# Graph attention on one core: seven of the twelve operations that finish a head are done on GpSimd instead of VectorE

## The edit

Of the twelve operations that finish a head, VectorE keeps the two sums and the three tiny ones (128x4: is the denominator zero, add, reciprocal). GpSimd does the two scalings and the join between them, and afterwards the division, the share of rows without edges, their sum and the addition of x. VectorE's sums stand at steps 2 and 3 of the next head and the tiny ones at steps 13 to 15. The buffers te, tf, lone and den stay single, so the sums of the next head wait until GpSimd has written the rows of this one.

```diff
@@ -422,12 +422,16 @@
         neg_done = m.sem("ga_neg_done")
         mask_used = m.sem("ga_mask_used")
         sums_read = m.sem("ga_sums_read")
-        steps = m.sem("ga_steps")
+        pool_steps = m.sem("ga_pool_steps")
+        joined = m.sem("ga_joined")
+        lone_done = m.sem("ga_lone_done")
+        den_done = m.sem("ga_den_done")
+        root_done = m.sem("ga_root_done")
+        rows_done = m.sem("ga_rows_done")
         stored = m.sem("ga_stored")
         block = ctx.enter_context(nc.Block())
-        TAIL = 12
-        COUNTED = TAIL - 1
-        TAIL_AT = NP2 - TAIL
+        POOLED = 5
+        TAIL_AT = 2
 
         @block.gpsimd
         def _(pool):
@@ -435,12 +439,40 @@
             pool.dma_start(identb[:], io["ident"]).then_inc(cast_in, 16)
             for q in range(4):
                 pool.dma_start(nat[:, q], io["adj"][0:CH, q * QJ:(q + 1) * QJ].rearrange("(t p) j -> p t j", p=P)).then_inc(adj_in[q], 16)
-            with pool.Fori(1, NC) as c:
+
+            def finish(c, h):
+
+                def by(f):
+                    return spread(f[:, bass.ds(c * TPC, TPC), h], 2, DA)
+                cols, done = slice(h * D, (h + 1) * D), c * (H * POOLED) + h * POOLED
+                pool.wait_ge(sums_read, c * (2 * H) + 2 * h + 2)
+                pool.tensor_tensor(te[:], te[:], by(keep.e1), ALU.mult).then_inc(pool_steps, 1)
+                pool.tensor_tensor(tf[:], tf[:], by(keep.f1), ALU.mult).then_inc(pool_steps, 1)
+                pool.wait_ge(pool_steps, done + 2)
+                pool.tensor_tensor(te[:], te[:], tf[:], ALU.add).then_inc(joined, 1)
+                pool.wait_ge(root_done, c * H + (h + 1))
+                pool.wait_ge(joined, c * H + (h + 1))
+                pool.tensor_tensor(te[:, :, 0:D], te[:, :, 0:D], den[:].to_broadcast([P, TPC, D]), ALU.mult).then_inc(pool_steps, 1)
+                pool.tensor_tensor(tf[:, :, 0:D], lone[:].to_broadcast([P, TPC, D]), spread(keep.mean[:, cols], 1, TPC),
+                                   ALU.mult).then_inc(pool_steps, 1)
+                pool.wait_ge(pool_steps, done + 4)
+                pool.tensor_tensor(te[:, :, 0:D], te[:, :, 0:D], tf[:, :, 0:D], ALU.add).then_inc(pool_steps, 1)
+                if h == 0:
+                    pool.wait_ge(x_in, c * 16 + 16)
+                    pool.wait_ge(stored, c * 16)
+                pool.wait_ge(pool_steps, done + 5)
+                pool.tensor_tensor(out[:, :, cols], te[:, :, 0:D], xr[:, :, cols], ALU.add).then_inc(rows_done, 1)
+
+            with pool.Fori(0, NC - 1) as c:
                 for q in range(4):
 
-                    pool.wait_ge(turned, c * NP2 + ((q + 1) * (NP2 // 4) - NP2))
-                    src = io["adj"][bass.ds(c * CH, CH), q * QJ:(q + 1) * QJ].rearrange("(t p) j -> p t j", p=P)
+                    pool.wait_ge(turned, c * NP2 + (q + 1) * (NP2 // 4))
+                    src = io["adj"][bass.ds(c * CH + CH, CH), q * QJ:(q + 1) * QJ].rearrange("(t p) j -> p t j", p=P)
                     pool.dma_start(nat[:, q], src).then_inc(adj_in[q], 16)
+                for h in range(H):
+                    finish(c, h)
+            for h in range(H):
+                finish(NC - 1, h)
 
         @block.sync
         def _(sp):
@@ -452,7 +484,7 @@
                 sp.dma_start(xr[:], io["x"][bass.ds(c * CH, CH), :].rearrange("(t p) f -> p t f", p=P)).then_inc(x_in, 16)
 
             def store(c):
-                sp.wait_ge(steps, c * (H * COUNTED) + H * COUNTED)
+                sp.wait_ge(rows_done, c * H + H)
                 sp.dma_start(io["x1"][bass.ds(c * CH, CH), :].rearrange("(t p) f -> p t f", p=P), out[:]).then_inc(stored, 16)
 
             for h in range(H):
@@ -484,7 +516,7 @@
                                                 nat[:, q, it, (2 * k + j) * P:(2 * k + j + 1) * P], identb[:])
                     last.then_inc(turned, 1)
 
-                pe.wait_ge(sums_read, c * H)
+                pe.wait_ge(sums_read, c * (2 * H))
                 for n in range(AHEAD):
                     turn(n)
                 for h in range(H):
@@ -492,7 +524,7 @@
                         for b in range(2):
                             pe.wait_ge(no_edge_kept[b], c * (NP2 // 2) + NP2 // 2)
                     if h > 1:
-                        pe.wait_ge(sums_read, c * H + (h - 1))
+                        pe.wait_ge(sums_read, c * (2 * H) + 2 * (h - 1))
                     for n in range(NP2):
                         if h == 0 and n + AHEAD < NP2:
                             turn(n + AHEAD)
@@ -544,44 +576,21 @@
                     parts = acc[h % 2][:].rearrange("p (i c) -> p i c", i=TPC)
                     def sum_of(r):
                         return parts[:, :, r * GW:(r + 1) * GW].rearrange("p i (r d) -> p i d r", r=PARTS)
-                    def by(f):
-                        return spread(f[:, bass.ds(c * TPC, TPC), h], 2, DA)
-                    cols = slice(h * D, (h + 1) * D)
-                    done = h * COUNTED + (k if k < 2 else k - 1)
-                    if done > 0:
-                        dve.wait_ge(steps, c * (H * COUNTED) + done)
-                    if k == 2:
-                        dve.wait_ge(sums_read, c * H + (h + 1))
                     if k == 0:
                         dve.wait_ge(mask_used, c * STEPS + (h + 1) * NP2)
-                        ins = dve.tensor_reduce(te[:], sum_of(0), AX.X, ALU.add)
+                        dve.wait_ge(rows_done, c * H + h)
+                        dve.tensor_reduce(te[:], sum_of(0), AX.X, ALU.add).then_inc(sums_read, 1)
                     elif k == 1:
-                        ins = dve.tensor_reduce(tf[:], sum_of(1), AX.X, ALU.add)
-                    elif k == 2:
-                        ins = dve.tensor_tensor(te[:], te[:], by(keep.e1), ALU.mult)
-                    elif k == 3:
-                        ins = dve.tensor_tensor(tf[:], tf[:], by(keep.f1), ALU.mult)
-                    elif k == 4:
-                        ins = dve.tensor_tensor(te[:], te[:], tf[:], ALU.add)
+                        dve.tensor_reduce(tf[:], sum_of(1), AX.X, ALU.add).then_inc(sums_read, 1)
                     elif k == 5:
-
-                        ins = dve.tensor_scalar(lone[:], te[:, :, D:DA], 0.0, None, ALU.is_equal)
+                        dve.wait_ge(joined, c * H + (h + 1))
+                        dve.tensor_scalar(lone[:], te[:, :, D:DA], 0.0, None, ALU.is_equal).then_inc(lone_done, 1)
                     elif k == 6:
-                        ins = dve.tensor_tensor(den[:], te[:, :, D:DA], lone[:], ALU.add)
+                        dve.wait_ge(lone_done, c * H + (h + 1))
+                        dve.tensor_tensor(den[:], te[:, :, D:DA], lone[:], ALU.add).then_inc(den_done, 1)
                     elif k == 7:
-                        ins = dve.reciprocal(den[:], den[:])
-                    elif k == 8:
-                        ins = dve.tensor_tensor(te[:, :, 0:D], te[:, :, 0:D], den[:].to_broadcast([P, TPC, D]), ALU.mult)
-                    elif k == 9:
-                        ins = dve.tensor_tensor(tf[:, :, 0:D], lone[:].to_broadcast([P, TPC, D]), spread(keep.mean[:, cols], 1, TPC), ALU.mult)
-                    elif k == 10:
-                        ins = dve.tensor_tensor(te[:, :, 0:D], te[:, :, 0:D], tf[:, :, 0:D], ALU.add)
-                    elif k == 11:
-                        if h == 0:
-                            dve.wait_ge(x_in, c * 16 + 16)
-                            dve.wait_ge(stored, c * 16)
-                        ins = dve.tensor_tensor(out[:, :, cols], te[:, :, 0:D], xr[:, :, cols], ALU.add)
-                    ins.then_inc(sums_read if k == 1 else steps, 1)
+                        dve.wait_ge(den_done, c * H + (h + 1))
+                        dve.reciprocal(den[:], den[:]).then_inc(root_done, 1)
 
                 def flat(tile):
                     return tile.rearrange("p j i -> p (j i)")
@@ -610,14 +619,12 @@
                         make_neg(h * NP2 + n)
                         if h == 0 and n % 2 == 1 and n + 2 < NP2:
                             keep_edges(n + 2)
-                        if h > 0 and n >= TAIL_AT:
+                        if h > 0 and n in (TAIL_AT, TAIL_AT + 1):
                             tail(h - 1, n - TAIL_AT)
-                for k in range(TAIL):
+                        if h > 0 and NP2 - 3 <= n:
+                            tail(h - 1, n - NP2 + 8)
+                for k in (0, 1, 5, 6, 7):
                     tail(H - 1, k)
-
-
-
-
 
 
 def products(pe, out, lhs, rhs, start=True, stop=True, shared=False):
```

## What the kernel has to compute

```python
Wh = jnp.einsum('nf,hfo->hno', x, W)                 # x: layer norm of 4096 x 256; H = 4 heads of 64
s1 = jnp.einsum('hno,ho->hn', Wh, a1)
s2 = jnp.einsum('hno,ho->hn', Wh, a2)
e = jax.nn.leaky_relu(s1[:, :, None] + s2[:, None, :], 0.2)
e = jnp.where(adj[None, :, :] > 0, e, -9e15)
att = jax.nn.softmax(e, axis=-1)
h_prime = jnp.einsum('hij,hjo->hio', att, Wh)
x = x + jnp.transpose(h_prime, (1, 0, 2)).reshape(N, H * 64)
```

## The kernel as it stood

| what | before |
| --- | --- |
| median of three runs (lowest, highest) | 2941.76 us (2941.09 to 2944.96) |
| the profiled execution: time, span | 2942.27 us, 2940.6 us |
| busy in the whole span: TensorE, VectorE, ScalarE, GpSimd | 2388.5, 2226.8, 1874.6, 309.5 us |
| the two mask operations (L595, L601), 512 each | 349.3 and 349.6 us, 683 ns each |
| the two sums (L557, L559), 32 each | 30.8 and 30.8 us, 964 ns each |
| the seven operations that the change moves, 32 each | 94.0 us, 417 to 423 ns each |
| the three tiny ones (L568, L570, L572), 32 each | 15.6 us, 155 to 170 ns each |

### Profiler output for the unedited kernel

How to read it: one execution, slowest core, us unless ns; L and a number is a source line. 1 busy time by engine, 2 the same in 40 slices (tenths; PEclk the granted TensorE clock), 3 DMA queues, 4 the chain that set the end, 5 groups by cost and what they waited for, 6 DMA issues and landing times. The chain is left out here.

```text
span 2940.6 us, 51411 instructions
## 1 busy us (share of the span) xinstructions
PE 2388.5 (81%) x18680; PEld 2008.4 (68%) x18680; DVE 2226.8 (76%) x3883; ACT 1874.6 (64%) x3271; POOL 309.5 (11%) x368
## 2 busy tenths in 40 slices
PE   5509889889889875869999999999660399999970
PEld 3309889889889864746666666666540299999970
DVE  3379899899899887758999888887453177777753
ACT  1248779779779761257888888888530176767640
POOL 0140000000000000010000000000025400000016
PEclk9859999999999987979999999999885699999985
DMA  2024413413412014653111000000123265655635
GB/s 66 1 57 91 81 25 71 81 33 63 81 39 57 20 38 123 192 142 101 60 69 53 16 15 15 15 15 24 52 78 121 97 222 194 218 202 209 209 118 155
DMA packets 133822, 258.88 MB, mean 88 GB/s; under 512 B 27588, under 2 KB 86084, under 8 KB 127172
## 3 DMA queue, kind: packets, MB, share of 16 engines
q0 software_dynamic: 29376, 136.53, 16.7%
q1 hardware_dynamic: 104200, 119.05, 13.7%
HBM read 230.94 MB, written 58.33 MB: 98 GB/s over the span
## 5 line engine op out<-in xcount | busy, mean ns | idle before, releaser
L529 ACT ACTIVATE ga_sign<-ga_s1b,s 128x512 bf16<-128x512 f32 x1024 | 659.9, 712 | 82.7 <-DVE ga_pos L595 82.2
L506 PE MATMUL ga_acc<-ge,ga_pos 128*128 128x195 bf16 x4096 | 436.1, 249 | 25.3 <-DVE ga_pos L595 25.3
L506 PE MATMUL ga_acc<-gf,ga_neg 128*128 128x195 bf16 x4096 | 437.3, 249 | 18.4 <-DVE ga_neg L601 17.2
L1170 DVE TENSOR_REDUCE sa_mx<-sa_ps_n 128x1 f32<-128x512 f32 (+2 forms) x576 | 369.4, 645 | 108.9 <-PE sa_ps_n L1051 60.7
L1152 ACT ACTIVATE sa_ps_s<-sa_ps_s 128x512 f32<-128x512 f32 (+1 forms) x576 | 316.3, 549 | 119.1 <-PE sa_ps_s L1072 95.2
L506 PEld LDWEIGHTS ga_acc<-gf,ga_neg 128*128 128x128 bf16 x4096 | 343.3, 98 | 60.4 <-DVE ga_neg L601 57.3
L1192 DVE TENSOR_TENSOR sa_pl<-sa_ps_s,sa_ph 128x512 fp32r<-128x512 f32 (+1 forms) x576 | 365.3, 637 | 10.7 <-ACT sa_ph L1160 9.9
L506 PEld LDWEIGHTS ga_acc<-ge,ga_pos 128*128 128x128 bf16 x4096 | 354.1, 98 | 27.2 <-DVE ga_pos L595 26.7
L595 DVE TENSOR_TENSOR ga_pos<-ga_sign,ga_no_edge 128x1024 bf16<-128x1024 bf16 x512 | 349.3, 683 | 29.3 <-ACT ga_sign L529 20.6
L601 DVE TENSOR_TENSOR ga_neg<-ga_pos,ga_no_edge 128x1024 bf16<-128x1024 bf16 x512 | 349.6, 683 | 0.0
L1160 ACT ACTIVATE sa_ph<-sa_ps_s 128x512 fp32r<-128x512 f32 (+1 forms) x576 | 323.6, 562 | 16.9
(11 more groups left out here) (295 smaller groups left out, 4820.7 us busy)
## 6 DMA issues: line engine op xcount, KB each, us to landing
ga_nat<-adj POOLq DMA_DIRECT2D x32, 1024.0 KB, 8.8
sorted_rows<-sa_zeros SPq DMA_DIRECT2D x6, 1664.0 KB, 6.3
ex_rows<-sorted_rows SPq DMA_DIRECT2D x39, 256.0 KB, 7.8
expert_rows<-ex_out SPq DMA_DIRECT2D x39, 256.0 KB, 7.5
ga_s1b<-s_rows SPq DMA_DIRECT2D x32, 256.0 KB, 3.4
sa_qa<-q_high SPq DMA_DIRECT2D x64, 128.0 KB, 3.2
va<-pq_va SPq DMA_DIRECT2D x16, 260.0 KB, 5.3
gp_x<-x SPq DMA_DIRECT2D x4, 1024.0 KB, 9.5
```

The source lines that it names most:

```text
L506: last = pe.matmul(acc[h % 2][:, it * 512 + r * GW:it * 512 + (r + 1) * GW], mask[:, step % MASKS, j, it * P:(it + 1) * P], g[:, jt * H + ...
L529: last = act.activation(sign[:, n % 2, j, :], s1b[:, h, :], ACT.Sign, bias=keep.s2[:, 2 * n + j, h:h + 1])
L1170: dve.tensor_reduce(mx[n % 2][:, it, kc:kc + 1], ps_n[f % 2][:, 0:cols], AX.X, ALU.max).then_inc(part_max[f % 2], 1)
```

## A guess before measuring

VectorE was taken to bound heads 1 to 3: 7.1 us a chunk removed, 9.0 us added by GpSimd's hold-ups, the chunk's end cancelling; net 1.9 us a chunk, 15 us in all, giving 2957 us, between 2930 and 2985.

## On the chip

New time over old: 1.0062, so slower.

| | before | after |
| --- | --- | --- |
| median of four runs | 2942.34 us | 2961.24 us |
| lowest and highest | 2941.09, 2944.96 us | 2958.56, 2962.24 us |
| after by before, 95% interval | | 1.0062 [1.0044, 1.0079] |
| span of the profiled execution | 2940.6 us | 2960.6 us |
| VectorE busy, GpSimd busy | 2226.8, 309.5 us | 2195.8, 600.4 us |

The change makes the kernel 18.9 us slower. VectorE has 31 us less busy time, and yet everything takes longer. The costliest groups of the page show why: the two mask operations (L595 and L601 before, 683 ns each) have become longer, though nothing in them was touched. Columns: line, engine, operation, tiles, count | busy us, mean ns of one | idle us ahead of them and what ended it.

A forecast was written before the change was run, and what follows sets the result against it.

The forecast's parts named there:

- VectorE sets the pace in heads 1 to 3: Graph attention: VectorE busy all 23.59 us of a head, so 21 removed operations are worth 7.1 us a chunk.
- The prediction's rival: Graph attention: bf16 masks not held up by GpSimd, heads at TensorE's pace, kernel about 2,895 us; chance of faster 0.2.
- its cap: Heads of the graph attention: TensorE's own work, some 21.6 us a head, limits the gain to near 2 us a head.
- GpSimd holds up the masks: Graph attention: GpSimd's operations seem to delay VectorE operations reading two SBUF tensors, masks included; 9.0 us a chunk.
- The price of one operation, 0.53 us: Delay of VectorE per GpSimd operation: 0.43 us, a quarter of the preparation's 1.73 us, about 0.53 us with a fixed part.
- the fixed part: Share of the estimated delay per GpSimd operation that raises 0.43 us to about 0.53 us.
- 17 of 28 operations a chunk meet masks: Graph attention: 17 GpSimd operations delay masks, 9.0 us a chunk; head 2's last four and all head 3's fall at chunk's end.
- At the chunk's end two things cancel: Chunk's end: head 3's sums lose 1.2 us waiting for GpSimd; VectorE reaches its 2.73 us pause some 1.3 us earlier.

## Looking back

### Why the prediction was right

The prediction was 2957 us, the measured time 2961.24 us. Its direction and main mechanism held. Several of its smaller steps came out differently, and that the sum still came so close is partly luck.

**VectorE sets the pace in heads 1 to 3, so the work taken from it is gained there.** Right. With GpSimd's operations cut to one column per tile (which leaves out most of the finished rows) the moved work is gone from VectorE and nothing comes back: a head took 21.43 us for 23.59 us and the kernel 2892.21 us. So moving the work was worth some 50 us. The prediction's rival, 2,895 us if GpSimd holds nothing up, is what this run measured, and its cap held too: TensorE was put at some 21.6 us a head, and in this run it started the eight matmuls of a mask every 0.68 us, 21.7 us for a head's 32 masks. VectorE, busy for 21.36 of the 21.43 us, was almost level with it.

**GpSimd holds up the masks.** Right, and the main cause of the outcome: while a GpSimd operation reads, the two-input masks of VectorE stand still, and while a mask runs, GpSimd's operation stands still. Four GpSimd operations and four masks that alternated took 0.97 to 1.06 us and 1.10 to 1.22 us, where they take 0.61 to 0.73 us and 0.68 us by themselves. The masks took 50.6 us more in all, and when memsets, which read nothing, took the place of GpSimd's long reading work, they took 682 and 681 ns and the kernel 2890.21 us. The difference of that run to the changed kernel, 71 us, is the price of the reads, with the waits that come of them; it is more than the 50 us that the move is worth. The Trainium skill, in "SBUF — State Buffer", section "Who interferes with whom", states that a VectorE instruction with two SBUF inputs contends with a GpSimd instruction that reads SBUF, "not with one that only writes it". The runs agree on both halves: 724 and 740 ns beside reads, 682 and 681 ns beside memsets.

**The price of one operation, 0.53 us.** The prediction took 0.43 us of it from the preparation of the tables, where a VectorE operation was held up by one of GpSimd; the fixed part, 0.10 us, had no row behind it. Right for seven such GpSimd operations beside the kernel before, whose results nobody waits for: a head took 27.31 us for 23.59 us, 0.53 us each. In the changed kernel itself it was less: in the chunk from 473.94 to 583.87 us the twelve masks that were held in full took 1.07 to 1.22 us for 0.68 to 0.69 us, 0.45 us more on average.

**17 of 28 operations a chunk meet masks.** Wrong in the count. In the same chunk twelve did in full and two in part (masks of 0.85 and 0.89 us). The others ran while VectorE stood still. In heads 1 to 3 it stood still for them: 1.91 us for the join of head 0, whose first scaling had stood for 12.31 us, and 1.45 us ahead of the sums of head 2. The prediction had no such waits in heads 1 to 3; over the eight chunks they were 3.1 us a chunk (66.3 us of waits for GpSimd in all, less the 2.93 and 2.24 us at each chunk's end). Count and waits erred in opposite ways: instead of 17 operations at 0.53 us, 9.0 us a chunk, it was 6.3 us of longer masks (50.6 by eight) and 3.1 us of these waits, 9.4 us.

**At the chunk's end two things cancel: the sums of head 3 wait longer, for GpSimd's rows of head 2, and VectorE comes to its pause at the loop's turn earlier.** Roughly right in the sum, not in its parts. The sums waited 2.93 us for 1.09 us before, 1.8 us lost where 1.2 us was said (2.2 less 1.09 is 1.1). And the cause was not the one named: with the buffers doubled, so that no sum waits for the rows of the last head, they still waited 2.81 us, for TensorE. That kernel took 2955.06 us, so all waits for those rows weigh about 6 us. VectorE then came to its pause 1.3 us earlier behind the sums, as was said (4.66 for 6.00 us), and the pause itself shrank from 2.73 to 0.31 us, which was not foreseen; why it does wasn't tested. Of these 3.8 us some 1.5 us arrived by the next chunk's first sum, as VectorE's waits for ScalarE's signs grew from 20.6 to 35.0 us in all, 1.8 us a chunk. So the chunk's end cost about 0.35 us, and heads 1 to 3 about 1.9 us (means of seven chunks between first sums, with the two mask steps, 2.4 us, by which the sums now stand earlier put back).

All in all a chunk took 111.56 us for 109.31 us, 2.25 us more, where 1.9 us was said.

### What to carry to other kernels

Before moving work from VectorE to an "idle" GpSimd, look at what VectorE does meanwhile. Here VectorE ran operations with two SBUF inputs back to back, and each GpSimd operation that reads cost it most of its own length: 0.45 to 0.53 us for one of 0.61 us, which had cost VectorE 0.34 us itself. A group that grows longer without having been touched is the sign of it, and one place of the trace before where both engines work at once gives the price. Work of GpSimd that only writes cost nothing that shows: memsets of 128x260 left the masks at 682 and 681 ns. So did very short reading operations (128x4, 0.20 us alone): the masks stayed at 683 and 681 ns.

### What the runs showed of the hardware that was not expected

- The two engines don't always take turns. Once GpSimd had got in, its operations and the masks alternated, four and four. But a ready GpSimd operation stood for 12.31 us while VectorE issued two-input operations without a gap; one of four columns (0.20 us alone) stood for 11.9 us. A reciprocal of 0.17 us between the masks let it in, and the operation then took 1.48 us in all. Where GpSimd worked beside the kernel before, tiny 128x4 operations with one and with two inputs let it in as well. In other heads of the changed kernel the same operation, ready 0.27 us behind the start of a mask instead of 0.30 us, got in at the next mask (0.89 us); whether those 30 ns decide it wasn't tested. The Trainium skill, "SBUF — State Buffer", section "SBUF: two separate sides", has the one that starts first keep the shared pair of ports "for the whole instruction" while the other blocks; the trace agrees, as each of four held masks ended 0.54 to 0.55 us behind the end of GpSimd's operation, which is most of a mask's own 0.68 us, and shows that the one that blocks isn't necessarily next.
- Tiny VectorE operations are held up as long as large ones: 0.71 us instead of 0.16 and 0.17 us, for 128x4. One of the two, a comparison, reads a single tensor; a reciprocal of a single tensor was not held (0.17 us, to 476.49 us) while GpSimd's operation, which ended at 476.88 us, ran beside it. What sets the two apart wasn't tested.
- The pause of VectorE at the loop's turn, 2.73 us in the kernel before, was 0.31 us in the changed one, where VectorE had waited 2.24 us for GpSimd shortly before it.
